# A language-model tower on one core: new order of the loads, splits and DVE steps at layer changes, and an own order for the last attention, whose key stack is read from ACT's queue

## The chip, the cores and the metric

The kernel runs on one core of a Trainium2 chip. The metric is device time in microseconds (us), the median of several runs. Engines: PE (TensorE), DVE (VectorE), ACT (ScalarE), POOL (GpSimd) and SP (SyncE, which issues DMAs). All five run their own instruction streams and meet at semaphores.

## What is computed

A batch of 8 sequences of 256 tokens, width 192, passes through a token block (attention and a ReLU MLP), a vision-style tower of 8 layers (layer norm, attention of 12 heads of width 16, MLP with gelu), a channel attention with a top-2 mixture of experts, a last attention with projection, and a last layer of one expert per token:

```python
h = _L0_tok_ref(x, ...)
h = h + _L0_attn_ref(_layernorm(h, axis=-1), ...)   # 8 layers
h = h + _L0_ffn_ref(_layernorm(h, axis=-1), ...)
h = h + _L1_attn_ref(_layernorm(h, axis=-1), ...)
h = h + _L1_ffn_ref(_layernorm(h, axis=-1), ...)
```

An attention layer of the tower, the part that matters most here:

```python
out = out + _msa(_layernorm(out, ln1_g[l], ln1_b[l]), qw[l], qb[l], kw[l], kb[l], vw[l], vb[l])
h = _layernorm(out, ln2_g[l], ln2_b[l])
h = jax.nn.gelu(h @ w1[l].T + b1[l], approximate=False)
out = out + (h @ w2[l].T + b2[l])
```

All data is fp32. Queries and keys are split into a high and a low part, whose products are added.

## The kernel before

`attention_stage` is built three times: "tok" (1 layer), "vit" (the tower, 8 layers) and "l1" (the last attention, without MLP). The work is cut into units, one for each sequence of a layer: 8 in tok and l1, 64 in vit. Every engine has a function `body(i, c)` for turn i, and `turns` runs it for i = 0 to N + 2. A turn is a software pipeline written out by hand: it holds the scores of unit i, the projections of unit i + 1, the input of unit i + 2, the softmax and weighted sum of unit i - 1, the end of the attention of unit i - 2 and the MLP of unit i - 3. The order within a turn is the order of the calls in `body`, on each engine for itself. b is the place of a unit within its layer (0 to 7).

The steps of a turn that the text speaks of, with their lines:

- PE: `scores` (L535), six head pairs, each into the same two PSUM banks, so that pair p + 1 waits for DVE's `maxima` of pair p (L928); `scores_t` (L556), the transposed scores that ACT's `exps` (L767) read, two banks in turn; `project` (L505, L508), tiles 0 and 1, then tile 2, which reuses their banks and waits for DVE's `low_parts` (L921), which waits for ACT's `high_parts` (L753); `max_t` (L546), the transpose of the maxima, after DVE's `negated` (L937, L939); `weighted` (L574), `values` (L521, L524), `output_t` (L587), `mlp_up` (L632 to L636), `mlp_down` (L648), `mlp_input_t` (L611, L612 in vit).
- SP, function `turn`: `write_parts` (L299, L301) writes the high and low parts of queries and keys to HBM, `read_stacks` reads them back in stacked form, six reads for the query stack `qs` and six for the key stack `ks` (L314), `write_max` and `read_max` (L324, L333) do the same for the negated maxima. The weights of the next layer are loaded in between. At b = 2 `load_mlp` waits for `h_ready`, the last hidden part of the old layer, which ACT makes in the middle of that turn, and stands ahead of `write_parts`. At b = 6 `load_compact` (L290) stands between the reads of `qs` and of `ks`.
- POOL: `norm` (L81 to L90), twelve small steps of a reciprocal square root; `add` (L412), the residual sums; in turn b = 2 `split_w1` (L431, L433), which cuts the MLP's first weights of the new layer into a rounded part and a rest, in four big instructions of 128x768 elements.
- DVE: `output` (L950, L953), `input_normed` (L877), `output_normed` (L971, L972; needs POOL's `norm(1)`), `mlp_split` (L1006 to L1010), `mlp_out` (L1019), `values` (L910), `projected` (L982), `projected_normed` (L875 to L999, tok alone).

The next turn's `scores` need the whole of `qs` and `ks` (`stacked`) and the last `maxima`. `scores_t` of the next turn needs `read_max`.

## Time and profile before

| what | value |
|---|---|
| median of 3 runs | 2923.51 us (2921.47 to 2930.31) |
| the profiled execution | 2931.5 us, its span 2929.4 us |
| PE busy | 2370.7 us (81%) |
| DVE, ACT, POOL busy | 1690.5, 1491.6, 576.4 us |
| mean granted clock of TensorE | 0.893 of full speed |
| stretch of tok | about 37 to 352 us |
| stretch of vit | about 392 to 1950 us |
| stretch of l1 | about 2372 to 2615 us |

The profiled execution is 8.0 us (0.27%) longer than the median of the runs. A "granted clock" of 1.0 is 2.4 GHz, of 0.5 is 1.2 GHz; a value between is a mean over a stretch with both.

### The profile page before, as it was taken

How to read it: one execution, taken by the hardware profiler on the slowest of the kernel's cores; microseconds unless marked ns; L12 is line 12 of the kernel's file. 1: busy time of each engine (PE TensorE's matmuls, PEld its weight loads, DVE VectorE, ACT ScalarE, POOL GpSimd, SP SyncE). 2: the span in 40 equal slices, each digit the busy share in tenths (PEclk: the TensorE clock that was granted, in tenths of full speed). 3: DMA queues.
4: the chain of work that ended last, by engine and by line, in shares of the span. 5: the costliest groups of instructions: out<-in, count | busy, mean ns of one | idle time of the engine just before them, and what ended most of it. 6: DMA issues, size and time to landing. Idle time of an engine off the chain costs nothing. (4 is left out here: it accounts for less than half of the span.)

```text
span 2929.4 us, 60112 instructions
## 1 busy us (share of the span) xinstructions
PE 2370.7 (81%) x17688; PEld 1859.4 (63%) x17688; DVE 1690.5 (58%) x4528; ACT 1491.6 (51%) x3068; POOL 576.4 (20%) x2121
## 2 busy tenths in 40 slices
PE   1798528998989989899898998947449827859998
PEld 0576415776767767677676776744349815539998
DVE  2566456777777777777777777632234545543222
ACT  0344216776767767677676776724114303433432
POOL 2012221233332233332323323210000010000000
PEclk9799757999999999999999999979659956879999
DMA  5331044545545455455555554300114224411000
GB/s 92 83 84 30 1 82 84 112 83 113 96 92 101 83 114 96 91 105 91 103 90 92 109 98 92 62 12 16 34 65 158 104 53 90 85 40 51 0 0 22
DMA packets 257347, 220.24 MB, mean 75 GB/s; under 512 B 75184, under 2 KB 248240, under 8 KB 257200
## 3 DMA queue, kind: packets, MB, share of 16 engines
q1 hardware_dynamic: 251440, 217.07, 35.8%
q0 software_dynamic: 768, 1.57, 0.4%
q14 instruction: 101, 0.83, 0.1%
q8 instruction: 46, 0.75, 0.1%
q10 hardware_dynamic: 4992, 0.02, 0.1%
HBM read 150.53 MB, written 68.03 MB: 75 GB/s over the span
## 5 line engine op out<-in xcount | busy, mean ns | idle before, releaser
L928 DVE TENSOR_REDUCE vit_mx<-vit_ps 128x4 f32<-128x1024 f32 x384 | 468.3, 1220 | 61.7 <-PE vit_ps L535 59.7
L767 ACT ACTIVATE vit_pt<-vit_ps 128x512 f32<-128x512 f32 x768 | 416.5, 594 | 96.3 <-PE vit_ps L556 93.9
L648 PE MATMUL vit_ps<-vit_w,vit_hid 128*128 128x192 f32 x1536 | 293.5, 335 | 0.6 <-ACT vit_hid L795 0.6
L648 PEld LDWEIGHTS vit_ps<-vit_w,vit_hid 128*128 128x128 f32 x1536 | 244.8, 190 | 22.4 <-issue 12.5
L535 PE MATMUL vit_ps<-vit_ks,vit_qs 48*128 48x256 f32 x1536 | 200.1, 340 | 49.6 <-DVE vit_mx L928 26.4
L81 POOL TENSOR_TENSOR vit_rt<-vit_rt 128x2 f32<-128x2 f32 x384 | 74.4, 194 | 842.8 <-DVE vit_rt L868 822.7
L795 ACT ACTIVATE vit_hid<-vit_ps,vit_b 128x256 f32<-128x256 f32 x384 | 181.0, 474 | 97.8 <-PE vit_ps L636 78.2
L574 PE MATMUL vit_ps<-vit_pt,vit_va 128*32 128x256 f32 x3072 | 218.2, 404 | 9.0 <-DVE vit_va L910 8.4
L535 PEld LDWEIGHTS vit_ps<-vit_ks,vit_qs 48*128 48x128 f32 x1536 | 119.4, 192 | 154.3 <-issue 79.5
L556 PE MATMUL vit_ps<-vit_qs,vit_ks 64*128 64x256 f32 x1536 | 182.5, 304 | 2.2 <-ACT vit_pt L767 2.2
L1916 ACT ACTIVATE ex_hid<-ex_ps,ex_b 128x256 f32<-128x256 f32 x192 | 91.1, 474 | 152.4 <-PE ex_ps L1862 152.4
L921 DVE SCALAR_TENSOR_TENSOR vit_cq<-vit_ps,vit_cb,vit_cq 128x256 fp32r<-128x256 f32 x192 | 87.0, 481 | 122.8 <-ACT vit_cq L753 122.7
L632 PE MATMUL vit_ps<-vit_xs,vit_w1h 128*128 128x256 f32 x384 | 141.5, 369 | 16.5 <-DVE vit_xs L1010 16.1
L556 PEld LDWEIGHTS vit_ps<-vit_qs,vit_ks 64*128 64x128 f32 x1536 | 130.7, 192 | 34.3 <-issue 28.0
L505 PE MATMUL vit_ps<-vit_xn,vit_wc 128*128 128x256 f32 x384 | 130.2, 452 | 16.0 <-DVE vit_cq L921 11.9
L753 ACT ACTIVATE vit_cq<-vit_ps,vit_cb 128x256 fp32r<-128x256 f32 x192 | 84.0, 472 | 101.6 <-PE vit_ps L505 101.2
L574 PEld LDWEIGHTS vit_ps<-vit_pt,vit_va 128*32 128x32 f32 x3072 | 86.2, 112 | 71.8 <-issue 24.7
L971 DVE TENSOR_SCALAR vit_xh<-x_stream,vit_mv,vit_rt 128x128 f32 (+1 forms) x128 | 62.6, 489 | 119.5 <-POOL vit_rt L87 119.5
L1875 PE MATMUL ex_ps<-ex_w,ex_hid 128*128 128x192 f32 x768 | 129.9, 326 | 0.0
L1875 PEld LDWEIGHTS ex_ps<-ex_w,ex_hid 128*128 128x128 f32 x768 | 124.2, 190 | 0.0
L877 DVE TENSOR_SCALAR vit_xh<-x_stream,vit_mv,vit_rt 128x192 f32 (+1 forms) x128 | 88.5, 731 | 60.0 <-POOL vit_rt L87 60.0
L1862 PE MATMUL ex_ps<-ex_x_hi,ex_w_hi 128*128 128x256 f32 x384 | 120.2, 313 | 3.3 <-DVE ex_w_lo L1948 3.3
(389 smaller groups left out, 5573.6 us busy)
## 6 DMA issues: line engine op xcount, KB each, us to landing
query_key_parts<-vit_cq SPq DMA_DIRECT2D x128, 384.0 KB, 3.1
vit_qs<-query_key_parts SPq DMA_DIRECT2D x384, 96.0 KB, 3.4
vit_ks<-query_key_parts SPq DMA_DIRECT2D x384, 96.0 KB, 4.5
moe_w<-in_moe_w_dram SPq DMA_DIRECT2D x16, 768.0 KB, 4.5
moe_w<-in_moe_w_dram SPq DMA_DIRECT2D x16, 576.0 KB, 4.9
query_key_parts<-tok_cq SPq DMA_DIRECT2D x16, 384.0 KB, 3.0
query_key_parts<-l_cq SPq DMA_DIRECT2D x16, 384.0 KB, 3.0
tok_qs<-query_key_parts SPq DMA_DIRECT2D x48, 96.0 KB, 3.1
```

The source lines that it names most:

```text
L505: last = mm(out, wc[:, 0, m, :], xn[:, cx, m % 2, :], start=True, stop=True)
L535: last = mm(ps[:, a, t * S:(t + 1) * S], qs[r:r + MROW, c, p, t * P:(t + 1) * P], ks[r:r + MROW, c, k_slot(p), :], start=True, stop=True)
L556: last = mm(ps[:, 3 + a, t * S:(t + 1) * S], ks[r:r + SLOT, c, k_slot(p), t * P:(t + 1) * P], qs[r:r + SLOT, c, p, :], start=True, stop=True)
L574: last = mm(ps[32 * j:32 * j + 32, 6, 0:S], va[:, c, t, hd, :], pt[:, hd, t, :], start=(t == 0), stop=(t == T - 1), skip_group_check=True)
L632: mm(out, w1h[:, 0, cols], xs2[:, 0, :], start=True, stop=False)
L648: last = mm(ps[:, 5, t * D:(t + 1) * D], hid[:, m, t * P:(t + 1) * P], w2[:, m, :], start=(m == 0), stop=(m == FC - 1))
L767: go(pt[:, hd, :, :].rearrange("p t s -> p (t s)"), ps[:, 3 + a, :], ACT.Exp, scale=SCALE).then_inc(p_ready, 1)
L795: go(hid[:, m, :], ps[:, 5 + 2 * ((m + 1) % 2), 0:S], ACT.Relu if tok else ACT.Gelu, bias=b1[:, m:m + 1]).then_inc(h_ready, 1)
L928: v.tensor_reduce(mx[:, p // HALF, p % HALF, :], ps[:, 0:2, :].rearrange("p a (t s) -> p (a t) s", t=T), AX.X, ALU.max).then_inc(mx_done, 1)
L1862: last = mm(ps[:, q % 2, 0:S], w[0:k, c, q * P:(q + 1) * P], xp[0:k, c, :], start=(c == 0 and n_pass == 0), stop=(c == 1 and n_pass == 2))
L1875: last = mm(ps[:, 2 + 2 * (j % 2) + t, 0:D], hid[:, j % 2, q, t * P:(t + 1) * P], w[:, q, :], start=(q == 0), stop=(q == FC - 1))
L1916: go(hid[:, j % 2, q, :], ps[:, q % 2, 0:S], func, bias=bias).then_inc(h_read, 1)
```

## The change

In vit, for layers after the first: SP's loads at b = 2 are taken apart. The small `ln2` loads go to the front of the turn with a semaphore of their own, the bias b1 goes to its end, and w2 goes to b = 3. The loads of b = 6 (`ln1`, `load_compact`) go behind the reads of `ks`. POOL does the two rounded parts of w1 first, then `norm(1)`, and waits for `output_normed` before the two rests and before the second `add`. DVE does `mlp_split` ahead of the first `maxima`, `mlp_out` ahead of `output_normed`, and `values` ahead of `negated`.

In tok, DVE does `values` ahead of `negated`, and `mlp_out` last in the turn.

In l1, each engine gets a function `short` in place of `body`: PE interleaves one `scores_t` with each `scores`, `output_t`, `normed_t` and `project_out` come earlier, POOL's `norm` and DVE's `input_stats` run one unit further ahead (i + 3), SP does `write_max` ahead of the reads of `qs`, and the six reads of `ks` are issued by ACT (`read_keys`), which waits for `parts_out` itself.

```diff
             def turn(i, b, l, first, last):
+                if not first and b == 2:
+                    sp.wait_ge(xn2_ready, 2 * l * B)
+                    load_twice(sp, ln2, wd["ln2"], l, 2, ln2_loaded)
                 if not first or b > 0:
-                    max_rows(i - 1, 1)
-                if not first and b == 2:
-                    sp.wait_ge(h_ready, l * B * FC)
-                    load_mlp(sp, l)
+                    write_max(i - 1, 1)
+                if not first and b == 3:
+                    sp.wait_ge(y_done, l * B)
+                    load(sp, w2_loads, l, w2_loaded)
+                if not first or b > 0:
+                    read_max(i - 1, 1)
...
                 if more:
                     write_parts(i + 1)
+                if l1:
+                    write_max(i, 0)
+                if more:
                     read_stacks(i + 1, (0,))
+                if not l1:
+                    write_max(i, 0)
+                if more and not l1:
+                    read_stacks(i + 1, (1,))
                 if not last and b == B - 2:
                     load(sp, ln_loads, l + 1, ln_loaded)
                     load_compact(sp, l + 1)
-                write_max(i, 0)
-                if more:
-                    read_stacks(i + 1, (1,))
                 read_max(i, 0)
...
                 if not first and b == 2:
-                    sp.wait_ge(y_done, l * B)
-                    load(sp, w2_loads, l, w2_loaded)
+                    sp.wait_ge(h_ready, l * B * FC)
+                    load(sp, mlp_loads, l, wm_loaded)
@@ POOL body
                 if l is not None:
-                    split_w1(l, (0,))
+                    split_w1(l, (0, 1))
                 if mlp and back2:
                     norm(1, pool2_step, i - 2, tok)
                 if l is not None:
-                    split_w1(l, (1, 2, 3))
+                    pool.wait_ge(xhat2_ready, i - 1)
+                    split_w1(l, (2, 3))
...
                 if vit and back3:
+                    if loop or i <= N + 1:
+                        pool.wait_ge(xhat2_ready, i - 1)
                     add(i - 3, yb, y_read, x_ready, B)
@@ PE, l1
+            def short(i, c, c1, c2, c3, now, nxt, later, back1, back2):
...
+                if now:
+                    scores(i, c, 2)
+                if back1:
+                    scores_t(i - 1, c1, 2)
+                    weighted(i - 1, c1, 0)
+                if back2:
+                    normed_t(i - 2)
+                if now:
+                    max_t(i, 0)
+                    scores(i, c, 3)
+                if back1:
+                    scores_t(i - 1, c1, 3)
+                if back2:
+                    project_out(i - 2)
+                if now:
+                    scores(i, c, 4)
+                if back1:
+                    scores_t(i - 1, c1, 4)
+                    weighted(i - 1, c1, 1)
...
@@ ACT, l1
+            def read_keys(u):
+                act.wait_ge(parts_out, 32 * (u + 1))
+                src = scratch[:, D:2 * D, :].rearrange("a (p h d) s -> a h d p s", h=2, d=DH)
+                for a in range(2):
+                    for r, part in enumerate(SPLIT_ROWS[1]):
...
+                        act.dma_start(to.bitcast(F32), src[part, a]).then_inc(keys_stacked, 16)
...
+            def short(i, c, now, nxt, later, back1, back2):
...
+                if now:
+                    max_kept(i, 0)
+                if nxt:
+                    read_keys(i + 1)
+                if back1:
+                    exps(i - 1, 3)
+                    exps(i - 1, 4)
+                    out_t(i - 1, 1)
+                if later:
+                    input_scaled(i + 2, (c + 2) % COPIES)
+                if back1:
+                    exps(i - 1, 5)
...
@@ DVE body
-                if now:
-                    maxima(i, 0)
                 if back3 and vit:
                     mlp_split(i - 3)
+                if now:
+                    maxima(i, 0)
...
                 if now:
                     maxima(i, 4)
+                if vit and back3:
+                    mlp_out(i - 3)
                 if vit and back2:
                     output_normed(i - 2)
...
-                if back3:
-                    mlp_out(i - 3)
                 if now:
                     maxima(i, 5)
-                    negated(i, 1)
                 if nxt:
                     values(i + 1, (c + 1) % COPIES)
+                if now:
+                    negated(i, 1)
+                if tok and back3:
+                    mlp_out(i - 3)
```

How the instructions stand now, at the three places that matter. First POOL in vit's turn b = 2, from the residual sum of the attention (`vit_att`) to that of the MLP (`vit_yb`); `vit_w1h` and `vit_w1l` are the rounded part and the rest of w1, and L87 is the last step of a `norm`. Before:

```order
L412 TENSOR_TENSOR x_stream<-x_stream,vit_att 128x384
...
L431 TENSOR_TENSOR vit_w1h<-vit_w,vit_one 128x768
...
L87 TENSOR_TENSOR vit_rt<-vit_rt 128x2
L431 TENSOR_TENSOR vit_w1h<-vit_w,vit_one 128x768
...
L433 TENSOR_TENSOR vit_w1l<-vit_w,vit_w1h 128x768
...
L433 TENSOR_TENSOR vit_w1l<-vit_w,vit_w1h 64x768
...
L412 TENSOR_TENSOR x_stream<-x_stream,vit_yb 128x384
```

and now:

```order
L425 TENSOR_TENSOR x_stream<-x_stream,vit_att 128x384
...
L444 TENSOR_TENSOR vit_w1h<-vit_w,vit_one 128x768
...
L444 TENSOR_TENSOR vit_w1h<-vit_w,vit_one 128x768
...
L87 TENSOR_TENSOR vit_rt<-vit_rt 128x2
L446 TENSOR_TENSOR vit_w1l<-vit_w,vit_w1h 128x768
...
L446 TENSOR_TENSOR vit_w1l<-vit_w,vit_w1h 64x768
...
L425 TENSOR_TENSOR x_stream<-x_stream,vit_yb 128x384
```

One of the three big instructions that stood behind `norm(1)` now stands ahead of it. Next DVE in vit, from the fifth `maxima` of one turn (first row) to the low parts of the next. Before:

```order
L928 TENSOR_REDUCE vit_mx<-vit_ps 128x4
L971 TENSOR_SCALAR vit_xh<-x_stream,vit_mv,vit_rt 128x128
...
L1019 TENSOR_TENSOR vit_yb<-vit_ps,vit_b 128x192 x2
...
L928 TENSOR_REDUCE vit_mx<-vit_ps 128x4
L937 TENSOR_SCALAR vit_nm<-vit_mx 128x12
...
L939 SCALAR_TENSOR_TENSOR vit_nm<-vit_mx,vit_nm 128x12
...
L910 TENSOR_TENSOR vit_va<-vit_ps,vit_bv 128x12x16 x2
...
L928 TENSOR_REDUCE vit_mx<-vit_ps 128x4
L1006 TENSOR_SCALAR vit_xs<-vit_xn 128x512
L1008 TENSOR_TENSOR vit_xl<-vit_xn,vit_xs 128x256
L1010 TENSOR_TENSOR vit_xs<-vit_xn,vit_xs 64x256
L921 SCALAR_TENSOR_TENSOR vit_cq<-vit_ps,vit_cb,vit_cq 128x256 x2
```

and now:

```order
L1044 TENSOR_REDUCE vit_mx<-vit_ps 128x4
...
L1135 TENSOR_TENSOR vit_yb<-vit_ps,vit_b 128x192 x2
L1087 TENSOR_SCALAR vit_xh<-x_stream,vit_mv,vit_rt 128x128
...
L1044 TENSOR_REDUCE vit_mx<-vit_ps 128x4
...
L1026 TENSOR_TENSOR vit_va<-vit_ps,vit_bv 128x12x16 x2
L1053 TENSOR_SCALAR vit_nm<-vit_mx 128x12
...
L1055 SCALAR_TENSOR_TENSOR vit_nm<-vit_mx,vit_nm 128x12
...
L1122 TENSOR_SCALAR vit_xs<-vit_xn 128x512
L1124 TENSOR_TENSOR vit_xl<-vit_xn,vit_xs 128x256
L1126 TENSOR_TENSOR vit_xs<-vit_xn,vit_xs 64x256
L1044 TENSOR_REDUCE vit_mx<-vit_ps 128x4
L1037 SCALAR_TENSOR_TENSOR vit_cq<-vit_ps,vit_cb,vit_cq 128x256 x2
```

`vit_yb` moved ahead of `vit_xh`, `vit_va` ahead of `vit_nm`, and `vit_xs`, `vit_xl` ahead of the next `maxima`. Last ACT in l1, from the exponentials of head pair 2 on. Now:

```order
L838 ACTIVATE l_mt<-l_ps 24x128
L832 DMA l_ks<-query_key_parts 16x6x256 x6
L845 ACTIVATE l_pt<-l_ps 128x512 x4
L851 ACTIVATE l_ot<-l_ps 128x256
L814 ACTIVATE l_xn<-l_ps 128x256
L814 ACTIVATE l_xn<-l_ps 64x256
L845 ACTIVATE l_pt<-l_ps 128x512 x2
```

The six DMA issues of the key stack stand between the kept maxima (`l_mt`) and the exponentials (`l_pt`) of pairs 3 and 4; before, ACT issued no DMA here.

## Rows read from the trace of the kernel before

**Rows 1.** windows, the stage vit: span, busy time of each engine, clock, DMA share, GB/s

```profile
392.00:1950.00 1558.00, 1404.72 (x11520) 1059.77 (x11520) 1125.61 (x3064) 1075.54 (x2116) 473.90 (x1685) 0.95 0.50 92
```

**Rows 2.** timeline of ACT, first maxima kept: start, duration, operation; then one window

```profile
840.10 0.27 ACT L760 ACTIVATE vit_mt<-vit_ps 24x128 f32<-24x128 f32 x1 [0.17 <-PE vit_ps L546]
...
869.33 0.27 ACT L760 ACTIVATE vit_mt<-vit_ps 24x128 f32<-24x128 f32 x1 [0.17 <-PE vit_ps L546]
...
935.59 0.27 ACT L760 ACTIVATE vit_mt<-vit_ps 24x128 f32<-24x128 f32 x1 [0.17 <-PE vit_ps L546]
...
960.18 0.27 ACT L760 ACTIVATE vit_mt<-vit_ps 24x128 f32<-24x128 f32 x1 [0.18 <-PE vit_ps L546]
...
1026.32 0.27 ACT L760 ACTIVATE vit_mt<-vit_ps 24x128 f32<-24x128 f32 x1 [0.18 <-PE vit_ps L546]
...
854.00:862.30 8.30, 7.10 (x46) 4.47 (x44) 5.26 (x12) 4.72 (x10) 0.99 (x1) 0.67 0.25 83
```

**Rows 3.** waits in vit: total us, times, longest us

```profile
PE vit_ps L611 <- DVE vit_xh L972: 37.4, 9, 4.7
...
PE vit_ps L535 <- DVE vit_mx L928: 26.4, 50, 2.5
...
SPq L268 <- ACT vit_hid L795: 39.6, 7, 5.9
```

**Rows 4.** timeline, turn b = 2 of vit

```profile
847.99 1.39 DVE L971 TENSOR_SCALAR vit_xh<-x_stream,vit_mv,vit_rt 128x128 f32 x1 [2.32 <-POOL vit_rt L87]
...
849.38 3.67 POOL L433 TENSOR_TENSOR vit_w1l<-vit_w,vit_w1h 128x768 fp32r<-128x768 f32 x2
...
853.45 0.47 PE L611 MATMUL vit_ps<-ident,vit_xh 128*128 128x128 f32 x1 [4.71 <-DVE vit_xh L972]
```

**Rows 5.** timeline, an ordinary turn of vit

```profile
876.13 0.35 DVE L971 TENSOR_SCALAR vit_xh<-x_stream,vit_mv,vit_rt 128x128 f32 x1 [1.87 <-POOL vit_rt L87]
...
877.16 0.62 DVE L1019 TENSOR_TENSOR vit_yb<-vit_ps,vit_b 128x192 f32<-128x192 f32 x2
...
878.97 0.50 PE L535 MATMUL vit_ps<-vit_ks,vit_qs 48*128 48x256 f32 x4 [0.58 <-DVE vit_mx L928]
...
880.20 0.64 PE L574 MATMUL vit_ps<-vit_pt,vit_va 128*32 128x256 f32 x8 [0.23 <-DVE vit_va L910]
...
883.58 0.88 DVE L921 SCALAR_TENSOR_TENSOR vit_cq<-vit_ps,vit_cb,vit_cq 128x256 fp32r<-128x256 f32 x2 [1.16 <-ACT vit_cq L753]
```

**Rows 6.** timeline, from turn b = 6 to b = 7 of vit

```profile
943.28 1.46 SPq L333 DMA_DIRECT2D vit_qs<-negated_maxima  x2
...
946.62 0.51 PE L535 MATMUL vit_ps<-vit_ks,vit_qs 48*128 48x256 f32 x4 [1.62 <-DMA vit_ks<-query_key_parts]
```

**Rows 7.** timeline of DVE and PE in tok

```profile
192.64 0.61 DVE L1019 TENSOR_TENSOR tok_yb<-tok_ps,tok_b 128x192 f32<-128x192 f32 x2
...
195.20 1.21 DVE L928 TENSOR_REDUCE tok_mx<-tok_ps 128x4 f32<-128x1024 f32 x1
...
196.56 0.50 PE L535 MATMUL tok_ps<-tok_ks,tok_qs 48*128 48x256 f32 x4 [0.90 <-DVE tok_mx L928]
...
202.54 1.13 PE L508 MATMUL tok_ps<-tok_xn,tok_wc 128*128 128x256 f32 x4 [0.96 <-DVE tok_cq L921]
```

**Rows 8.** timeline, a turn of l1; the last row is from the program's start

```profile
2474.82 0.51 PE L535 MATMUL l_ps<-l_ks,l_qs 48*128 48x256 f32 x4
...
2482.97 0.44 SPq L301 DMA_DIRECT2D query_key_parts<-l_cq  x1
...
2485.85 0.47 PE L546 MATMUL l_ps<-ident,l_nm 128*128 128x128 f32 x1 [3.49 <-DVE l_nm L939]
...
2486.01 2.68 SPq L314 DMA_DIRECT2D l_qs<-query_key_parts  x6
...
2489.17 2.69 SPq L314 DMA_DIRECT2D l_ks<-query_key_parts  x6
...
0.72 11.27 ACTq L1137 DMA_DIRECT2D tok_cb<-in_tok_bqk_dram  x24
```

More of the change, by code:

```diff
@@ L658, in body @@
                 c1, c2, c3 = (c - 1) % COPIES, (c - 2) % COPIES, (c + 1) % COPIES
+                if l1:
+                    short(i, c, c1, c2, c3, now, nxt, later, back1, back2)
+                    return
                 if now:
@@ L692, in body @@
                     scores_t(i - 1, c1, 1)
-                if proj and back2:
+                if tok and back2:
                     normed_t(i - 2)
@@ L701, in body @@
                     scores(i, c, 4)
-                if proj and back2:
+                if tok and back2:
                     project_out(i - 2)
@@ L802, in body @@
                 back3 = mlp and (loop or i >= 3)
+                if l1:
+                    short(i, c, now, nxt, later, back1, back2)
+                    return
                 if back1:
@@ L824, in body @@
                     exps(i - 1, 1)
-                if proj and back2:
+                if tok and back2:
                     normed(i - 2)
@@ L1040, in body @@
                 back3, back4 = mlp and (loop or i >= 3), tok and i >= 4
+                if l1:
+                    short(i, c, now, nxt, later, back2)
+                    return
+                if back3 and vit:
+                    mlp_split(i - 3)
                 if now:
                     maxima(i, 0)
-                if back3 and vit:
-                    mlp_split(i - 3)
                 if back3 and tok:
```

104 lines of the change are left out of this document (93 added, 11 removed).

## The prediction

> **What bounds the kernel now.** I read the windows by stage first: vit takes 1558 of the 2929.4 us of the span, with PE busy 1404.7 us of them at a mean clock of 0.95 [rows 1]. So PE is the bound there, and a gain must come from the stretches in which PE stands still or runs at the lower of its two levels. Then I read how far the turns lie apart, by ACT's first kept maxima of each turn [rows 2]. From turn b = 2 of one layer (840.10) to that of the next (1026.32) it is 186.2 us. Of these, the turn from b = 2 to b = 3 takes 869.33 - 840.10 = 29.2 us and that from b = 6 to b = 7 960.18 - 935.59 = 24.6 us; the other six take (186.2 - 29.2 - 24.6) / 6 = 22.1 us each. The layer change thus costs 7.1 + 2.5 us per layer over the ordinary turn, seven times.
>
> The waits say why. PE waited for `output_normed` (L611 behind L972) 37.4 us in nine waits, up to 4.7 us, and SP's queue stood at a weight load for ACT's last hidden part 39.6 us in seven waits [rows 3]. In ordinary turns PE waited 50 times for the last `maxima`, 26.4 us in all. The timeline of b = 2 shows the first of these at work: DVE's small `tensor_scalar` instructions run from 847.99 until PE goes on at 853.45, over 5.4 us, the first of them 1.39 us long, while POOL runs its big split instructions, two of them in 3.67 us [rows 4]. In an ordinary turn the first of the same four takes 0.35 us, and all four are done in 877.16 - 876.13 = 1.03 us [rows 5]. POOL's large instructions hold DVE up. After the stall PE's clock is 0.67 over 8.3 us [rows 2], between its two levels, so the stall is paid for twice.
>
> **Turn b = 2, seven times.** POOL's three large instructions behind `norm(1)` become two, and they now wait for `output_normed`. The four DVE instructions then end at 847.99 + 1.03 = 849.0, and the last `maxima` (1.22 us, as the 1.21 of [rows 7]) at 850.2. PE, which stood ready at 853.45 - 4.71 = 848.74, would want to start the next scores 0.6 us later (878.97 - 0.58 = 878.39 against transposes that start at about 877.8 in the ordinary turn, so 0.6), at 849.35. It is late by 0.9 us, with the wait at its start 1.1. The rests, 3.67 us, run until about 852.8. Into these falls `mlp_split`, which would start at about 851.6: its first instruction is of the kind that was held up, so I charge 0.9 us. A stall of this size costs something of the clock as well; the 8.3 us at 0.67 after 4.7 us of stall hold 2.7 us, and for a third of the stall I take 0.7. The turn is 22.1 - 0.5 (below) + 1.1 + 0.9 + 0.7 = 24.3 instead of 29.2 us: 4.9 us, times 7 = **34 us**. The bounds are 7.2 us a turn, if nothing of these three comes, and 2.9, if they are nearly double. That SP no longer waits for the hidden part is worth nothing alone but is needed: it held the write of the parts back by up to 5.9 us [rows 3], and the key stack would have been the next to come late. The `ln2` loads that now stand at the turn's head cost SP some 1.6 us of issue, at a time at which it only precedes `write_max`, and its rows are needed 12 us later. The load of w2 at b = 3 stands ahead of `read_max`, also needed late in the turn. Both cost nothing as long as those maxima have their slack.
>
> **Turn b = 6, seven times.** PE waited 1.62 us for `ks` there [rows 6], whose six reads stood behind five loads. These now stand behind the reads. What comes late next is `read_max(i, 0)`: before, its issue began at 943.28, and it ends no later now, since the same loads precede it; PE got past its use in the step after 946.62. Without the wait PE wants it at about 945.2. So up to 1 us of stall stays; I take 1.0 with its clock, and get 22.1 - 0.5 + 1.0 = 22.6 instead of 24.6: 2.0 us, times 7 = **14 us** (bounds 0 and 18).
>
> **Ordinary turns of vit.** `mlp_out` (0.53 us from its start at 877.16 to the `maxima` behind it) moves into DVE's wait of 1.87 us for POOL's root [rows 5]. The last `maxima` then ends 0.53 us earlier, and of PE's 0.58 us wait 0.05 is left. `values` before `negated` removes the wait of 0.23 us at `weighted`, but the negated maxima now end at about 879.3, so that `max_t` waits some 0.25 us. Net 0.5 us. `mlp_split` first makes the low parts no earlier and no later: DVE had 1.16 us of idle time before them [rows 5], and the `maxima` that now stands behind 1.3 us of splitting is needed only by the scores after them. The wait of that kind was there 50 times in the stage [rows 3]; leaving out the 14 turns at layer changes, the first ones and the last ones, I count 42 x 0.5 = **21 us** (bounds 0 and 25).
>
> **tok gets slower.** There `mlp_out` with its statistics is 195.20 - 192.64 = 2.56 us long [rows 7]. It moves from before the last `maxima` to the turn's end, and so ahead of the next turn's `maxima`, `projected_normed` and the low parts that `project` tile 2 waits for. Before, PE went from the turn's first scores (196.56) to that tile (202.54) in 5.98 us, with 0.96 us of waiting, so DVE was the chain. The scores come 0.9 us earlier (their wait is gone), the low parts 1.5 us later; the turn gets 1.5 us longer. Four or five turns have this step: **-7 us** (bounds -3 and -14, the latter if the new stalls cost clock too).
>
> **l1.** The turn is 23.5 us. PE stands 3.49 us for the negated maxima, and the key reads are issued only after the six query reads and `write_max` [rows 8]. In the new order three blocks of `scores_t` and the transposes fill that stall. I walked one new turn, from the first scores at 0. The second part write, at 2482.97 - 2474.82 = 8.15 us before, comes at 9.0, since `output` now stands ahead of the low part. It lands 2486.01 - 2482.97 = 3.04 us later, at 12.0. ACT waits for that, then issues six reads. An issue on its queue took 11.27 / 24 = 0.47 us, so 2.8 us, until 14.8. Only then does it do the exponentials of pair 3, on which PE's fourth block waits (to about 15.4), and 4.6 us of PE work follow (rest of `scores_t`, `weighted`, transposes, last scores, `values`). The turn ends at 20.0, with 1 us of lower clock 21.0. Gain 2.5 us, times 7 = **17.5 us**. At the start ACT scales the input of unit 1 before it issues the first key reads, 3 us later than SP did; turn 0 has the same gain, and I set the two off. Bounds 0 (ACT's wait eats all) and 26 (turns of 19.9 us).
>
> **Sum.** 34 + 14 + 21 - 7 + 17.5 = 79.5 us. The profiled execution, 2931.5 us, becomes 2852.0; the median shown is 8.0 us lower, so I predict **2844 us**.
>
> **The rivals.**
> A: two-input DVE instructions are held up too. No row shows one beside a large POOL instruction; at b = 2 the second step of `negated` and the second of `mlp_split` would each wait for the rest of a POOL instruction (1.8 us), some 1.3 us more per turn, 9 us in all: 2853 us. The Trainium skill, "SBUF — State Buffer", section "SBUF: two separate sides", says just this: a DVE instruction with two SBUF inputs, and not only one in a fast mode, is blocked while GpSimd reads SBUF. With the `tensor_scalar` of 1.39 us the trace agrees. Chance 0.16.
> B: the key reads gain nothing in l1. ACT stands before pair 3 until the parts have landed, and the turn stays at 23.5 us; with 3 us at the start that is 2844 + 17.5 + 3 = 2864 us. For it: 3.04 us of landing and 2.8 us of issues lie on ACT's path. Against: PE's work in the turn fills most of it. The Trainium skill, "DMA: Bandwidth & Descriptors", section "Issuing engines are not separate DMA queues", speaks against the change: two issuers share the same 16 engines, and only issue time is saved. No row of before has two issuers at once. Chance 0.12.
> C: slower. `mlp_split` waits for ACT's scaled input at the turn's head, and DVE with it, ahead of `maxima` and low parts. It decides once DVE is held more than its 1.16 us of slack [rows 5]. With 2.7 us, 1.5 us is added to each of 58 turns: +87, and the 21 are lost, so 2844 + 87 + 21 = 2952 us. Against: in tok's order DVE had such a chain, in vit ACT ends its scaling before the first scores are half done. Chance 0.04.
> D: the ordinary turns gain nothing (the wait for `maxima` only moves to `max_t`): 2865 us. Chance 0.06.
> E: nearly all terms at their low ends: 20 + 0 + 0 - 14 + 0 = 6, about 2917 us. Chance 0.02.
>
> **Numbers.** The forecast has 0.60, its own range being 2820 to 2868 us. With A, B, D and half the distance to the low ends the range is 2812 to 2890 us; C, E and the far tails are left out. A measurement of this kernel tells 0.3%, 8.8 us, from no change. Faster: 0.60 + 0.16 + 0.12 + 0.06 = 0.94; same: 0.02 (E); slower: 0.04 (C).
>
> **What would show it.** In vit: the distance of kept maxima at b = 2 is 23.5 to 25.5 us, at b = 6 22 to 23.5, else 21.6; L611's counterpart waits below 1 us; SP's wait for the hidden part stands at the turn's end. In tok the turns go from 28 to about 29.5 us, with PE waiting for low parts and for the transposes' input. In l1 PE's longest wait is at `scores_t` of pair 4, after ACT's six issues, and turns are 20 to 22 us. I am wrong if ordinary turns stay at 22.1, if b = 2 keeps a stall of over 3 us, or if l1's turns stay above 23.

## The result, and the profile after

The changed kernel takes 2900.88 us (median of five runs, 2892.56 to 2906.50), the kernel before 2923.51 beside it; the ratio is 0.9918, with a 95% interval of 0.9891 to 0.9944. The gain is 23 us where 79.5 were forecast, and 2900.9 lies above the upper end of the range, 2890. The profiled execution has a span of 2904.7 us against 2929.4, so its difference of 24.7 us is what the terms below have to explain.

From the first scores of each stage to its last, and from the distances of ACT's kept maxima (L838 now, L760 before; seven turns of each kind in vit, the mean is given):

| term | before, us | after, us | gained | forecast |
|---|---|---|---|---|
| vit, turn b = 2 to 3 | 29.6 | 24.0 | 7 x 5.6 = 39 | 34 |
| vit, turn b = 6 to 7 | 24.67 | 29.14 | -7 x 4.47 = -31 | +14 |
| vit, all other turns (ordinary one 22.1, now 21.6) | | | 22 | 21 |
| vit's first scores come | 415.1 | 430.1 | -15 | -7 |
| all that comes behind vit's last scores, l1 in it | | | 10 | 17.5 |
| span | 2929.4 | 2904.7 | 24.7 | 79.5 |

vit as a whole went from 1481.6 to 1451.4 us, which is 39 - 31 + 22. The 10 us of the last term are 12.8 gained between l1's first and its last scores (186.2 us, now 173.4), less 1.8 ahead of them and 1.5 behind. One term has the wrong sign, and it alone holds 45 of the 55 us that are missing.

The waits in vit from its first to its last scores, after the change (what waits, for what, total us, times, longest):

```profile
ACT vit_xn L812 <- DMA vit_ln<-in_vit_ln_dram: 34.3, 7, 5.2
PE vit_ps L523 <- DVE vit_cq L1037: 34.2, 63, 1.5
...
PE vit_ps L576 <- ACT vit_pt L845: 30.2, 9, 4.5
...
PE vit_ps L555 <- DMA vit_ks<-query_key_parts: 11.2, 11, 3.5
...
PE vit_ps L652 <- DVE vit_xs L1126: 7.2, 7, 1.2
PE vit_ps L555 <- DVE vit_mx L1044: 6.6, 10, 2.5
...
PE vit_ps L631 <- DVE vit_xh L1088: 3.0, 7, 0.4
```

Two waits that answer to [rows 3] are nearly gone: `output_normed` went from 33.0 us to 3.0 (the 37.4 of [rows 3] are of a longer stretch and hold two more waits, which are still there), and the last `maxima` from 26.4 in 50 times to 6.6 in ten. The wait for the key stack went from 23.2 us in 15 times to 11.2. One wait has grown, in the ordinary turns too: PE stands before `project` tile 2 for DVE's low parts 34.2 us in 63 times. In the kernel before, the same stretch has

```profile
PE vit_ps L632 <- DVE vit_xs L1010: 12.2, 45, 1.3
PE vit_ps L505 <- DVE vit_cq L921: 10.1, 19, 1.5
```

The low parts are not late: DVE itself stands idle for ACT's high parts, and PE, whose other waits are gone, comes to this step earlier. In one ordinary turn, DVE and PE:

```profile
892.24 0.88 DVE L1037 SCALAR_TENSOR_TENSOR vit_cq<-vit_ps,vit_cb,vit_cq 128x256 fp32r<-128x256 f32 x2 [0.76 <-ACT vit_cq L821]
```

```profile
893.17 0.70 PE L523 MATMUL vit_ps<-vit_xn,vit_wc 128*128 128x256 f32 x2 [0.57 <-DVE vit_cq L1037]
```

And two waits are new, ACT's for `ln1` (4.7 us in six times before) and PE's for ACT's exponentials (2.2 us in four times before). Both come seven times or little more. Seven is the number of layer changes. The timeline of one shows how they hang together, first SP and ACT, then PE:

```profile
945.41 2.67 SPq L317 DMA_DIRECT2D vit_ks<-query_key_parts  x6
948.27 0.38 SPq L269 DMA_DIRECT2D vit_ln<-in_vit_ln_dram  x1
948.84 1.03 SPq L291 DMA_DIRECT2D vit_wc<-in_vit_wq_dram  x2
949.96 1.87 SPq L291 DMA_DIRECT2D vit_wc<-in_vit_wk_dram  x2
952.05 1.47 SPq L336 DMA_DIRECT2D vit_qs<-negated_maxima  x2
```

```profile
953.14 1.01 ACT L812 ACTIVATE vit_xn<-vit_ps,vit_ln 128x256 f32<-128x256 f32 x2 [4.89 <-DMA vit_ln<-in_vit_ln_dram]
```

```profile
954.69 1.27 PE L576 MATMUL vit_ps<-vit_qs,vit_ks 64*128 64x256 f32 x4 [4.11 <-ACT vit_pt L845]
955.89 1.97 PE L539 MATMUL vit_ps<-vit_wv,vit_xn 128*128 128x128 f32 x8
```

At b = 6, `input_scaled(i + 2)` already scales the first unit of the next layer and needs the next layer's `ln1`. Now that load goes out at 948.27, behind the six key reads, and ACT stands 4.89 us. In the kernel before, the same load went out ahead of the maxima and the key reads:

```profile
936.98 0.38 SPq L268 DMA_DIRECT2D vit_ln<-in_vit_ln_dram  x1
...
939.80 0.45 SPq L324 DMA_DIRECT2D negated_maxima<-vit_mt  x1
940.37 2.70 SPq L314 DMA_DIRECT2D vit_ks<-query_key_parts  x6
```

```profile
941.00 1.01 ACT L744 ACTIVATE vit_xn<-vit_ps,vit_ln 128x256 f32<-128x256 f32 x2 [0.40 <-DMA vit_ln<-in_vit_ln_dram]
```

Behind ACT's scaling stand its last exponentials, and PE waits 4.11 us for those. The stall is paid for twice here as well: `values` (L539) takes 1.97 us behind it, at a granted clock of 0.50, against the 1.10 us of the same eight instructions at b = 2 of the same profile.

The turn b = 2 went as forecast, and its rows show POOL's big instructions beside DVE's again, now at `mlp_split`. DVE, then POOL, then PE:

```profile
862.58 0.35 DVE L1087 TENSOR_SCALAR vit_xh<-x_stream,vit_mv,vit_rt 128x128 f32 x1 [1.51 <-POOL vit_rt L87]
...
865.87 1.93 DVE L1122 TENSOR_SCALAR vit_xs<-vit_xn 128x512 fp32r<-128x512 f32 x1
867.84 1.10 DVE L1124 TENSOR_TENSOR vit_xl<-vit_xn,vit_xs 128x256 fp32r<-128x256 f32 x1
```

```profile
863.78 3.73 POOL L446 TENSOR_TENSOR vit_w1l<-vit_w,vit_w1h 128x768 fp32r<-128x768 f32 x2 [1.30 <-DVE vit_xh L1088]
867.59 1.06 POOL L425 TENSOR_TENSOR x_stream<-x_stream,vit_yb 128x384 f32<-128x384 f32 x1
```

```profile
863.76 0.33 PE L631 MATMUL vit_ps<-ident,vit_xh 128*128 128x128 f32 x1 [0.43 <-DVE vit_xh L1088]
...
869.51 0.35 PE L652 MATMUL vit_ps<-vit_xs,vit_w1h 128*128 128x256 f32 x1 [1.16 <-DVE vit_xs L1126]
```

The 1.39 us of [rows 4] is 0.35, PE's 4.71 us are 0.43, and the split instructions now hold up `mlp_split` instead: L1122 takes 1.93 us, 0.43 in an ordinary turn. PE waits 1.16 us for the last of them (L1126), and 1.0 to 1.2 us in six of the seven turns of this kind.

In tok, PE's waits in one turn and the piece behind them:

```profile
207.37 0.66 PE L501 MATMUL tok_ps<-ident,tok_xh 128*128 128x128 f32 x4 [1.60 <-DVE tok_xh L1003]
...
208.54 1.29 PE L526 MATMUL tok_ps<-tok_xn,tok_wc 128*128 128x256 f32 x4 [0.52 <-DVE tok_cq L1037]
209.63 6.05 PE L659 MATMUL tok_ps<-tok_xn,tok_w 128*128 128x256 f32 x20
```

From the first scores (200.47) to `project` tile 2 it is now 8.07 us instead of 5.98 [rows 7]: 2.1 longer where 1.5 was forecast. PE then does twenty matmuls of `mlp_up` in 6.05 us at a granted clock of 0.74, which took 4.51 us at 1.00 before:

```profile
203.51 4.51 PE L639 MATMUL tok_ps<-tok_xn,tok_w 128*128 128x256 f32 x20
```

In l1, the DMA issues of the stage (KB of one, median us from issue to landing):

```profile
query_key_parts<-l_cq SPq DMA_DIRECT2D x12, 384.0 KB, 2.7
l_qs<-query_key_parts SPq DMA_DIRECT2D x42, 96.0 KB, 6.3
l_ks<-query_key_parts ACTq DMA_DIRECT2D x42, 96.0 KB, 6.7
```

The same view of the kernel before, in which all reads come from SP:

```profile
l_qs<-query_key_parts SPq DMA_DIRECT2D x42, 96.0 KB, 3.0
l_ks<-query_key_parts SPq DMA_DIRECT2D x42, 96.0 KB, 3.6
```

With two issuers at once each read takes about twice as long. The waits of the stage, PE's:

```profile
PE l_ps L576 <- ACT l_pt L845: 12.9, 7, 2.4
PE l_ps L555 <- DMA l_qs<-query_key_parts: 11.8, 5, 4.5
...
PE l_ps L555 <- DMA l_ks<-query_key_parts: 5.6, 1, 5.6
...
PE l_ps L566 <- DVE l_nm L1055: 4.1, 7, 2.2
```

The 3.49 us for the negated maxima [rows 8] are gone (24.6 us in the stage before, 4.1 now). Two new waits took their place. One is for ACT's exponentials, behind its six issues (3.5 us in the stage before). The other is for query reads, at the start of a turn.

### The profile page after: what moved, and what is told of

It is laid out like the page before. It is cut to its first block and busy times, and to the rows that moved or that the text cites. A ratio compares the mean times of both kernels' runs of the same rounds, so it can differ in the third digit from the quotient of the medians.

```text
span 2904.7 us, 60271 instructions
## 1 busy us (share of the span) xinstructions
PE 2353.3 (81%) x17688; PEld 1862.0 (64%) x17688; DVE 1674.6 (58%) x4528; ACT 1483.1 (51%) x3068; POOL 577.0 (20%) x2121
## 3 DMA queue, kind: packets, MB, share of 16 engines
q1 hardware_dynamic: 246064, 212.35, 35.2%
## 5 line engine op out<-in xcount | busy, mean ns | idle before, releaser
L668 PEld LDWEIGHTS vit_ps<-vit_w,vit_hid 128*128 128x128 f32 x1536 | 244.7, 190 | 22.6 <-issue 12.6
L555 PE MATMUL vit_ps<-vit_ks,vit_qs 48*128 48x256 f32 x1536 | 200.0, 340 | 18.7 <-DMA vit_ks<-query_key_parts 11.2
L523 PE MATMUL vit_ps<-vit_xn,vit_wc 128*128 128x256 f32 x384 | 124.1, 434 | 37.8 <-DVE vit_cq L1037 36.1
L594 PEld LDWEIGHTS vit_ps<-vit_pt,vit_va 128*32 128x32 f32 x3072 | 83.3, 112 | 63.6 <-issue 11.2
L523 PEld LDWEIGHTS vit_ps<-vit_xn,vit_wc 128*128 128x128 f32 x384 | 66.4, 200 | 83.6 <-DVE vit_cq L1037 49.8
```

Source lines behind the costliest of these rows:

```text
L523: last = mm(out, wc[:, 0, m, :], xn[:, cx, m % 2, :], start=True, stop=True)
L555: last = mm(ps[:, a, t * S:(t + 1) * S], qs[r:r + MROW, c, p, t * P:(t + 1) * P], ks[r:r + MROW, c, k_slot(p), :], start=True, stop=True)
L594: last = mm(ps[32 * j:32 * j + 32, 6, 0:S], va[:, c, t, hd, :], pt[:, hd, t, :], start=(t == 0), stop=(t == T - 1), skip_group_check=True)
L668: last = mm(ps[:, 5, t * D:(t + 1) * D], hid[:, m, t * P:(t + 1) * P], w2[:, m, :], start=(m == 0), stop=(m == FC - 1))
```

## The experiments

All but run 8 start from the changed kernel, which stands at 0.9918 of the kernel before; the ratio given is always to the kernel before. A gain or a loss in us is the difference of two such ratios. 0.001 is 2.9 us. Runs of one kernel differ by some 0.3%, so where a few us matter I read the turns in the profile.

**1. Only the ln1 load moves up.**

```diff
                 if l1:
                     write_max(i, 0)
+                if not last and b == B - 2:
+                    load(sp, ln_loads, l + 1, ln_loaded)
                 if more:
                     read_stacks(i + 1, (0,))
...
                 if not last and b == B - 2:
-                    load(sp, ln_loads, l + 1, ln_loaded)
                     load_compact(sp, l + 1)
                 read_max(i, 0)
```

> Base: the changed kernel. Only the ln1 load of the next layer moves, from behind the key stack's reads to the place ahead of the query stack's reads; the twelve weight loads stay behind the reads. Theory 1 (ACT's scaled input waits for ln1, and that alone lengthens b = 6): the turns from b = 6 to b = 7 go from 29.2 to 22 to 23 us, ACT's wait for vit_ln from 34 us in seven to under 7, and the time falls by 7 x 6.5 = 45 us, to about 2856. Theory 2 (the twelve compact weight loads or read_max behind them are late as well, ln1 only the first of several): the turns stay at 24.5 us or more and the gain is 30 us or less. Theory 3 (b = 6 is long for another cause): no change.

2872.67 us, ratio 0.982 (0.980 to 0.984): 29 us gained. The turns of b = 6 are 24.2, 26.5, 26.0, 26.5, 25.8, 24.3 and 24.2, mean 25.4. ACT's wait for ln1 is gone from the list. That is between the theories, and closer to 2: ln1 was the first of several. (The weights behind it are four issues a layer, not twelve as the expectation has it.) In the list PE waits for what comes next:

```profile
PE vit_ps L556 <- DMA vit_ks<-query_key_parts: 12.3, 18, 1.6
PE vit_ps L577 <- DMA vit_qs<-negated_maxima: 12.3, 7, 2.0
```

**2. All of b = 6's layer loads back ahead of the key reads.**

```diff
+                if not last and b == B - 2:
+                    load(sp, ln_loads, l + 1, ln_loaded)
+                    load_compact(sp, l + 1)
                 if not l1:
                     write_max(i, 0)
...
-                if not last and b == B - 2:
-                    load(sp, ln_loads, l + 1, ln_loaded)
-                    load_compact(sp, l + 1)
                 read_max(i, 0)
```

> Base: the changed kernel. The ln1 load and the twelve weight loads both go back ahead of the key stack's reads, all else stays changed. Theory 1 (their move is the whole loss of b = 6): b = 6 turns return to 24.2 us (24.7 of before less the 0.5 of an ordinary turn), the time to 2866. If it stays above 26, something else of the change lengthens b = 6.

2871.27 us, ratio 0.9808 (0.9784 to 0.9832): 32 us gained. The turns have a mean of 25.1 (22.8 to 26.4), 0.9 above the 24.2 expected. The move of these loads is nearly all of the loss of b = 6: without it, the changed kernel is 1.9% faster than the kernel before. Run 1, in which the weights stay behind the key reads, has turns of 25.4. So the key reads ahead of the weights gain nothing as long as `read_max` stands behind them.

**3. ln1 ahead of the reads, `read_max` ahead of the weights.** As in 1, and:

```diff
+                read_max(i, 0)
                 if not last and b == B - 2:
                     load_compact(sp, l + 1)
-                read_max(i, 0)
```

> Base: the changed kernel. ln1 is loaded ahead of the query stack's reads, and read_max(i, 0) stands ahead of the compact weight loads, which come last. With ln1 alone moved, the turns of b = 6 were 24.2 to 26.5 us, mean 25.4, with PE waiting 1.1 us for the key stack and 1.8 us for the negated maxima. Theory 1 (read_max behind 4 us of weight issues is the rest): b = 6 turns of 22 to 23 us, the wait for the negated maxima gone, 7 x 2.9 = 20 us less than with ln1 alone, a ratio of 0.975 to the kernel before. Theory 2 (the weights' packets on the 16 DMA engines delay the reads, wherever they are issued): turns stay above 24.

2844.19 us, ratio 0.9745 (0.973 to 0.976): 51 us gained on the changed kernel, 22 of them by `read_max`. The turns are 21.5 to 22.7, mean 22.0, and the wait for the negated maxima is gone. Theory 1 holds, in the turn and in the total. The weights' packets do not matter where they stand last.

**4. tok's DVE order of before.**

```diff
                 if tok and back2:
                     projected(i - 2)
+                if tok and back3:
+                    mlp_out(i - 3)
                 if now:
                     maxima(i, 5)
+                if tok and now:
+                    negated(i, 1)
                 if nxt:
                     values(i + 1, (c + 1) % COPIES)
-                if now:
+                if vit and now:
                     negated(i, 1)
-                if tok and back3:
-                    mlp_out(i - 3)
```

> Base: the changed kernel. In the stage tok alone DVE gets its order of before back (mlp_out ahead of the last maxima, negated ahead of values); vit and l1 stay as changed. Theory 1 (tok's 2.7 us a turn come from mlp_out at the turn's end, ahead of the next low parts): turns of 28.0 us instead of 30.7, the time falls by 13 to 15 us. Rival (the lower clock at vit's and tok's change, or PE's order, which is the same in both, makes it): turns stay above 30 and the time falls by less than 5 us.

2885.72 us, ratio 0.9853 (0.9833 to 0.9874): 19 us gained, with an error of some 10. The turns read 27.8, 28.0, 28.0, 28.3 and 29.6 against 29.7, 30.7, 30.7, 30.9 and 30.4, so 10.7 us lie in these five. The step is DVE's order, and not PE's, which is the same in both. The edit takes back the place of `mlp_out` and that of `values`; which of the two it is was not run apart, but `mlp_out` is 2.56 us long [rows 7].

**5. vit's DVE order of before, `mlp_split` still first.**

```diff
-                if vit and back3:
-                    mlp_out(i - 3)
                 if vit and back2:
                     output_normed(i - 2)
+                if vit and back3:
+                    mlp_out(i - 3)
...
                 if now:
                     maxima(i, 5)
+                if vit and now:
+                    negated(i, 1)
                 if nxt:
                     values(i + 1, (c + 1) % COPIES)
-                if now:
+                if tok and now:
                     negated(i, 1)
```

> Base: the changed kernel. In vit DVE's mlp_out goes back behind output_normed and negated ahead of values; mlp_split stays first. Theory (mlp_out in DVE's wait for POOL's root brings the last maxima 0.5 us earlier, in each ordinary turn): those turns go from 21.6 back to 22.1 us, the time rises by 20 to 28 us. Rival (mlp_split's new place gave it): turns stay at 21.6.

2926.43 us, ratio 1.0004 (0.9987 to 1.0021): 25 us lost. Ordinary turns are 22.1 us again, and in vit PE waits for the last `maxima`:

```profile
PE vit_ps L555 <- DVE vit_mx L1044: 33.4, 55, 2.5
```

That is 26.8 us more than in the changed kernel, about what was lost. The edit also takes back `values` ahead of `negated`, which trades one wait for another:

```profile
PE vit_ps L594 <- DVE vit_va L1026: 9.5, 45, 0.3
PE vit_ps L566 <- DVE vit_nm L1055: 7.8, 3, 3.3
```

The first is not in the changed kernel's list, the second is 15.0 us in 35 times there. So nearly all of the 0.5 us a turn comes from the place of `mlp_out`. `mlp_split` first gives nothing by itself: PE's wait for the split input falls from 12.2 us to 1.6, but PE then waits for the low parts, 35.2 us in this run too. What the turns would be with `mlp_out` moved and `mlp_split` left in its old place was not run.

**6. POOL's split of w1 back.**

```diff
                 if l is not None:
-                    split_w1(l, (0, 1))
+                    split_w1(l, (0,))
                 if mlp and back2:
                     norm(1, pool2_step, i - 2, tok)
                 if l is not None:
-                    pool.wait_ge(xhat2_ready, i - 1)
-                    split_w1(l, (2, 3))
+                    split_w1(l, (1, 2, 3))
```

> Base: the changed kernel. Only POOL's order of the w1 split at b = 2 goes back (one instruction, norm(1), three instructions, no wait for output_normed). Theory (POOL's large instructions hold up DVE's small tensor_scalar, and that stall was most of b = 2): the turns of b = 2 go from 24.0 back to 28.5 to 29.1 us, the time rises by 7 x 4.8 = 34 us. Rival (SP's earlier loads and freed queue gave the gain): the turns stay under 26 and the time rises by less than 12 us.

2926.50 us, ratio 1.0013 (1.0001 to 1.0024): 28 us lost. The turns of b = 2 are 27.7 to 29.2, mean 28.7, and PE's wait for `output_normed` is back, as long as in the same stretch of the kernel before:

```profile
PE vit_ps L630 <- DVE vit_xh L1087: 33.0, 7, 4.7
```

So 4.7 of the 5.6 us of b = 2 are POOL's order. What is left is not told apart further; SP's freed queue and `mlp_out` can both be in it.

**7. l1's keys from SP, the new order kept.** The edit takes `read_keys`, `keys_stacked` and the waits on it out of l1 and puts the key reads behind the query reads:

```diff
-                if more and not l1:
+                if more:
                     read_stacks(i + 1, (1,))
...
-                if nxt:
-                    read_keys(i + 1)
```

> Base: the changed kernel. In l1 the six key reads are issued from SP's queue again, right behind the query reads; the new order of l1 stays. Theory 1 (ACT's six issues, 2.8 us on the path of the exponentials, eat the gain): turns fall from 22.7 to about 21 us, the first scores come 2 to 3 us earlier, in all 12 to 15 us. Rival (the order gives what there is, and keys behind the query reads land later than from ACT by 2 us): turns of 22 to 23.5, the time within 5 us of the changed kernel.

2895.96 us, ratio 0.9897 (0.9879 to 0.9915). The seven distances of l1 add up to 154.8 us, against 158.6 in the changed kernel. But the same l1 code in the profiles of runs 1 to 6 gives 152.4 to 157.9. So the 4 us are spread, not an effect, and the 6 us of the total lie within both intervals. In the new order the issuer makes no difference that I can measure. The waits moved, though. That for ACT's exponentials fell from 12.9 us to 0.8, and those for the two stacks, 11.8 and 5.6 us, became one:

```profile
PE l_ps L551 <- DMA l_ks<-query_key_parts: 27.8, 8, 4.5
```

**8. The issuer alone, on the kernel before.** All orders as before, and:

```diff
                 if now:
                     max_kept(i, 0)
+                if l1 and nxt:
+                    read_keys(i + 1)
                 if back1:
                     exps(i - 1, 1)
```

> Base: the kernel before. Only the issuer changes: l1's key reads come from ACT's queue, behind the first kept maxima, all orders stay. Theory (two issuers share the same 16 engines, and ACT pays 2.8 us for its issues ahead of exponentials): the l1 turns stay at 23.2 us or get up to 1 us longer, the ratio is 0.999 to 1.003. Rival (the earlier issue of the keys is what gave l1 its 0.5 us a turn): turns of 22.7 us or less, a ratio of 0.998 or less.

2955.74 us, ratio 1.0107 (1.0084 to 1.0131): 31 us slower, and both the theory and the rival missed. The l1 turns are 23.2 to 28.0 us, in all 183.9 against 162.3, which is 22 of the 31 us. PE's longest waits are:

```profile
PE l_ps L551 <- DVE l_nm L958: 24.6, 8, 3.5
PE l_ps L561 <- ACT l_pt L782: 14.5, 8, 3.8
```

The wait for the negated maxima stayed as it was. The one for ACT's exponentials was 3.5 us in the kernel before and is 14.5: ACT now stands for the landing and its issues ahead of them. That is half of the 22 us; the other half, and the 9 us outside the seven turns, are not told apart further.

**9. Half the bytes, all the issues.** Base: the changed kernel. In l1 each read takes the slice `[0:HALF]` of the six head pairs, on SP's and on ACT's queue.

```diff
+                            js = slice(0, HALF if l1 else PAIRS)
-                            sp.dma_start(to.bitcast(F32), src[part, a]).then_inc(stacked, 16)
+                            sp.dma_start(to.bitcast(F32), src[part, a][:, js, :]).then_inc(stacked, 16)
```

> Base: the changed kernel. In l1 each of the twelve stack reads moves three of the six head pairs only, 48 KB instead of 96 KB; the number of issues, their queues and every wait stay. The other three pairs of l1's stacks are not filled, so this part of l1's computation is left out. Theory 1 (the 16 DMA engines are the limit from the first read to the last landing, 11 us for 1.15 MB, and PE waits 2.8 us for it a turn): the reads land in about 4 us instead of 6.2 and 6.7, PE's wait for the stacks goes, turns fall from 22.3 to 19.5 to 20 us, the time by 15 us or more, to a ratio of 0.987. Theory 2 (the issues and the landing time of one read set it, not the bytes): turns stay above 21.5, the time within 5 us.

2883.49 us, ratio 0.9864 (0.9837 to 0.9892): 16 us less. The landing times are about those of one issuer again, and PE's wait for query reads, 11.8 us, is gone from the list:

```profile
l_qs<-query_key_parts SPq DMA_DIRECT2D x36, 48.0 KB, 3.1
l_ks<-query_key_parts ACTq DMA_DIRECT2D x36, 48.0 KB, 3.3
```

Issues, queues and waits are the same, so it is what the reads move that takes the time, and not their number. Whether it is the bytes or the DMA packets is not told apart: on ACT's queue the packets fall with the bytes, from 4704 in 42 reads to 2304 in 36. The seven turns add up to 142.9 us, 13 below the mean of the profiles with full reads. That is 20.4 us a turn and not the 19.5 to 20 expected: PE still waits 12.8 us for ACT's exponentials, as in the changed kernel.

**10. l1's way to the stacks shortened at its head.** On run 7's kernel:

```diff
-                if back2:
-                    weighted(i - 2, c2, 2)
                 if nxt:
                     project(i + 1, (0, 1), c3)
+                if back2:
+                    weighted(i - 2, c2, 2)
```

and likewise `high_parts` ahead of `out_t` on ACT and `low_parts` of tile 2 ahead of `output` on DVE.

> Base: the changed kernel with all stack reads on SP's queue. In l1 the way to the stacks is shortened at its head: project of tiles 0 and 1 goes ahead of weighted on PE (1.07 us), the high parts ahead of out_t on ACT, the low part of tile 2 ahead of output on DVE (0.9 us). Theory (l1 is bound by the way from the parts over DRAM to the next stacks, PE waits 3.4 us for it at each turn's start): the turns fall by 1.1 to 1.5 us, the time by about 8 us, to a ratio of 0.987 to the kernel before. Rival (PE or ACT is l1's bound): no change, or slower by what the moved steps now stand in the way.

2900.93 us, ratio 0.9932 (0.9917 to 0.9946): 0.0035 or 10 us more than run 7, with turns of 23.1 to 24.0, the last 20.0. The forecast was wrong twice over. The stall for the keys stayed, and behind it PE's clock is low; here are the windows of the stall and of three stretches behind it (us, busy time of PE, PE's weight loads, DVE, ACT, POOL, then PE's clock, DMA share, GB/s):

```profile
2475.00:2477.20 2.20, 0.00 (x0) 0.00 (x0) 0.00 (x0) 0.00 (x0) 0.00 (x0) 0.72 0.43 52
2477.20:2479.00 1.80, 1.63 (x9) 1.11 (x9) 0.95 (x1) 0.12 (x1) 0.00 (x0) 0.50 0.00 0
2479.00:2483.00 4.00, 3.71 (x12) 2.62 (x16) 0.28 (x1) 1.10 (x3) 0.00 (x0) 0.53 0.04 10
2483.00:2487.00 4.00, 3.99 (x42) 2.68 (x42) 2.08 (x4) 2.78 (x6) 0.00 (x0) 1.00 0.00 0
```

`project` of tiles 0 and 1 is now among the first steps behind the stall and takes 3.69 us at the lower level instead of 1.99 at the full one. And `write_max` (issued at 2466.92) stands on SP ahead of the reads. Their parts, sent off at 2463.40, had landed at 2466.4, and the first read goes out at 2467.29, 0.9 us later.

**11. Runs 3, 4, 7 and 10 together.**

> All that helped together on the changed kernel: ln1 and read_max ahead of the weights at b = 6, tok's DVE order of before, key reads of l1 on SP with project first. If the places are independent, as the theory has it, the gains add up: 49 + 14 + 7 + 8 = 78 us below the changed kernel, a ratio of 0.965 to the kernel before. If one takes the place of another, it is less than 60.

2841.68 us, ratio 0.9736 (0.9721 to 0.9751): 53 us below the changed kernel, less than the 60 of the expectation's lower case. tok's turns (27.8 to 28.3) and those of b = 6 (21.5 to 22.3) are both as good as alone; l1's seven take 161.5 us, so run 10's step costs time here too.

**12. The same without run 10's step.**

> The changed kernel with ln1 and read_max ahead of the weights at b = 6, tok's DVE order of before, and l1's key reads on SP behind the query reads, without project first. The version with project first had l1 at 161.5 us for seven turns, the changed kernel with the keys on SP alone 154.7. So 7 us less than 2841.7 of that version, a ratio of 0.971 to the kernel before, the fastest yet. If l1's order does not matter once vit ends elsewhere in time, it is 0.9736 again.

2842.54 us, ratio 0.9712 (0.9685 to 0.9738), and l1's seven turns in 155.4 us. The time of the whole kernel does not show that run 10's step is out. This is the best ratio, 60 us below the changed kernel and 84 below the kernel before; its interval touches those of runs 3 and 11.

## Why the prediction was wrong, and where it was right

**b = 2 (34, measured 39): right**, in place and mechanism. The small DVE instructions end in time, and run 6 shows that POOL's order does it. The 24.3 us of the sum were 24.0. `mlp_split` is held up as charged, by 1.5 us (1.93 less 0.43) instead of 0.9, and PE waits 1.16 us for it; the stalls at the turn's start were 0.43 and 0.47 us instead of 1.1. The 0.7 us for the clock did not come: it stayed at 1.00 from 862 to 878 us.

**b = 6 (14, measured -31): the first step that failed.** The prediction said that the five loads "now stand behind the reads" and asked "what comes late next". It answered with `read_max` alone, which did not move against those loads. It did not ask who waits for the loads that were moved. The trace of before had the answer: `ln1` was issued at 936.98, and ACT's scaling began at 941.00, having waited 0.40 us for it (4.7 us in six waits in the stage). Its consumer had no slack at all, and the load now stands behind `write_max` and six key reads, which took SP 3.3 us (939.80 to 943.07). The compact weights have theirs one turn later. Run 1 takes 29.1 to 25.4 by moving this one load. The second error is of size: `read_max` behind the weights was priced at "up to 1 us", and it was a wait of 1.76 us in the mean with its clock behind it; run 3 takes 25.4 to 22.0 by this alone. It also goes out later than the prediction had it ("it ends no later now"): 8.80 us behind the kept maxima (943.25 to 952.05) where it was 7.69 (935.59 to 943.28), since the four issues of the weights take 3.0 us now and took 2.1. So even with ln1 in time the forecast gain would not have come: run 1 has 25.4, the kernel before 24.7. With both repaired the turn is better than the 22.6 of the forecast. Moving the key reads up pays only if `read_max` moves with them.

**Ordinary turns (21, measured 22): right in the sum.** Run 5 shows that `mlp_out` is nearly all of it. That `mlp_split` ahead of `maxima` makes the low parts no later holds too: DVE still stands idle before them, 0.76 us in the turn shown. PE's wait for them, which went from 10.1 us in 19 times to 34.2 in 63, was in no term. It is what now follows on the waits that were taken away.

**tok (-7, measured -15 at vit's start, 13 of it in five turns): right in mechanism, too small.** Counted from the turn's first scores, the low parts came 2.1 us later instead of 1.5, and `projected_normed` now also holds up PE's transposes (1.60 us, L501). The 2.7 us of the turn shown are these 2.1, less the 0.9 of the wait for `maxima` at its start, which is gone, and 1.5 of clock: the twenty matmuls of `mlp_up`, 6.05 us instead of 4.51. The bound of -14, "if the new stalls cost clock too", was the value to take, since [rows 2] had already shown a stall that cost clock.

**l1 (17.5, measured 10 in the profile, 3.6 of it in the seven turns, 22.7 us each instead of 21): the second step that failed, the landing of the reads.** The walk through the turn priced the landing of the parts (3.04 us) and ACT's issues (2.8 us). It had no term for the twelve reads themselves, 1.15 MB. They were hidden before, behind the wait for the negated maxima. With that wait gone, they set when the next turn starts: from 2470.61, the first issue, to 2481.37, the next scores, are 10.8 us, where the walk had 8.0 (12.0 to 20.0). PE waits for them at five of the seven turns' starts, up to 4.5 us. Run 9 shows that it is what the reads move, run 7 that two issuers bring nothing here. The rest of the gain lies at the end of the stage, where no reads are left to wait for: from the last unit's first kept maxima to the last `weighted` it is 17.6 us instead of 26.1.

**The rivals.** A (two-input DVE instructions held up) came in one of its two steps. L1124, whose inputs both lie in SBUF, has a median of 0.426 us in 64 instructions and takes 1.10 at 867.84, beside POOL's `add` (867.59 to 868.65), and as much in the other six turns of this kind. The Trainium skill, "SBUF — State Buffer", section "SBUF: two separate sides", says that a DVE instruction with two SBUF inputs is blocked while a GpSimd instruction that reads SBUF has the shared ports, and the trace agrees. The other step, the second of `negated` (L1055), took its usual 0.17 us: at 865.67 it stood just between POOL's two big instructions, the second of which begins at 865.68. The 0.67 us that L1124 loses are part of the 1.16 us that PE waits for L1126 behind it, some 5 us in seven turns by this estimate; the forecast of the turn hid them, since its charges for the start and the clock were too high. B (the keys gain nothing) is what happened to the issuer: what l1 gained is the order's. C and D did not come. The loss at b = 6 was on no list. The slower rival was sought in the instruction that was put first and not in the load that was put last. None of the three signs of being wrong came either (ordinary turns of 21.6, no stall over 3 us at b = 2, l1's turns below 23): they watched the terms that held.

Two numbers of the prediction do not follow from its own working. The upper bound of b = 2 is 29.2 - 21.6 = 7.6 us a turn, not 7.2, and half the distance from 2844 us to the low ends at 2917 is 2881 us, not 2890. The measured time lies above either.

The four kernels with the two parts of l1's change, by their seven turns:

| | old order | new order |
|---|---|---|
| keys from SP | 162.3 | 154.8 |
| keys from ACT | 183.9 | 152.4 to 158.6 |

The queue change costs 22 us in the old order and nothing in the new one. PE's waits show the difference. The wait for ACT's exponentials comes in both orders, 14.5 us in the old and 12.9 in the new. In the new order PE waits for the stacks as well, 27.8 us with the keys from SP and 17.4 from ACT, so that one wait takes the place of the other. In the old order the stacks were waited for only 4.3 us, and there was nothing to save. Which of the moves in the new order of l1 brings its 7.5 us was not run apart.

## What to carry to other kernels

When a load is moved behind something, list its consumers and the time of the first one, besides asking what the freed place brings; a load for the next layer may have its first reader in this one. Put the urgent small transfer ahead of the bulk: here the order ln1, stack reads, maxima, weights was worth 51 us over the order as changed. A wait that is removed uncovers transfers that were hidden behind it, so price the next one by what it moves before a gain is booked, and do not count on a second queue to make them faster.

## What the runs showed of the hardware

Two issuers at once made each 96 KB read take 6.3 and 6.7 us where one issuer had 3.0 and 3.6, so that twelve reads ended no sooner: from the first issue to the next scores it is 10.6 to 11.2 us with two, in the turns in which PE waited for them, and 9.4 to 9.9 with one (run 7; 9.9 is 2461.85 to 2471.76). The Trainium skill, "DMA: Bandwidth & Descriptors", section "Issuing engines are not separate DMA queues", says that only issue time is saved, and the traces agree: here not even that was seen at the end. The engine that issues pays for it, 2.8 us for six issues. With its wait for the landing this made the kernel of run 8 31 us slower.

I had not expected stalls of nearly one length to differ so much. In run 4's l1 PE stood 2.79 us for query reads, and the clock stayed at 1.00 over the next 7 us. In run 7 it stood 3.36 us for the keys, the granted clock was 0.66 from 2474 to 2478, and `project` took 3.32 us instead of 1.99. In run 4 the same turn had another stall of 1.93 us, which ended 4.8 us before this one began. What makes the difference was not tested.
